# Eight-core attention and mixture-of-experts layer: values by head pairs, token gathers five blocks ahead, three sum tables, four buffers of the down weights

**Trace summary.** One profiled execution on the slowest core, in us unless ns is written; L12 is line 12 of the kernel. 1 busy time (PEld: TensorE's weight loads), 2 busy tenths in 40 slices (PEclk: granted clock), 3 DMA queues, 4 the chain that ended last, 5 costly groups with the idle time before them and its releaser, 6 DMA issues.

```text
span 2580.2 us, 31354 instructions; the slowest of 8 cores (2513.4 to 2580.2 us)
## 1 busy us (share of the span) xinstructions
PE 2015.9 (78%) x10291; PEld 943.8 (37%) x10480; DVE 696.0 (27%) x1291; ACT 662.3 (26%) x1241; POOL 802.3 (31%) x802
## 2 busy tenths in 40 slices
PE   4888888889699888986675777969697888777383
PEld 1444444434144333432232333424343434333231
DVE  0133333322733202020021122212132222212158
ACT  0344444421223020201102222313232322222131
POOL 1111111000700155651112344526263635434213
PEclk9877777889799999998898988979898988888787
DMA  9699999645993465758669998897999798898963
GB/s 156 132 216 184 175 175 163 115 71 101 105 115 58 64 140 113 149 107 169 138 153 201 219 195 161 163 206 147 194 169 216 136 216 176 158 205 176 171 230 126
DMA packets 139225, 404.14 MB, mean 157 GB/s; under 512 B 43360, under 2 KB 48880, under 8 KB 125120
## 3 DMA queue, kind: packets, MB, share of 16 engines
q0 software_dynamic: 108000, 334.11, 72.6%
q1 hardware_dynamic: 31072, 68.02, 8.3%
HBM read 955.24 MB, written 150.37 MB: 428 GB/s over the span
## 4 chain that ended last, share of the span: by engine, by line
DMA 42%; PE 34%; issue 9%; DVE 7%; POOL 4%; ACT 2%; another core or an unknown queue 1%; DVEq 0%; ACTq 0%; SPq 0%; POOLq 0%
DMA yl<-ysb,meta_i 23%; PE pA L504 7%; PE pA L341 5%; DMA dns<-dn 5%; PE pA L437 4%; DMA w2s<-w,widx 4%; DMA ups<-up 4%; PE pB L517 3%; DMA w1s<-w,widx 3%; PE pA L469 2%; DMA x0b<-xkv 2%; PE pA L547 2%; PE pC L517 1%; DVE sprob L978 1%
## 5 line engine op out<-in xcount | busy, mean ns | idle before, releaser
L547 PE MATMUL pA<-w1s,xT 128*128 128x512 bf16 x1479 | 376.6, 408 | 112.2 <-DMA w1s<-w,widx 108.0
L1289 POOL DMA_INDIRECT yl<-ysb,meta_i x95 | 158.7, 1670 | 529.9 <-DMA yl<-ysb,meta_i 418.3
L547 PEld LDWEIGHTS pA<-w1s,xT 128*128 128x128 bf16 x1520 | 152.9, 104 | 297.1 <-issue 161.1
L504 PE MATMUL pA<-x1b,ups 128*128 128x512 bf16 x1003 | 227.0, 384 | 29.8 <-DMA ups<-up 28.7
L560 PE MATMUL pC<-w2s,hT 128*128 128x512 bf16 x728 | 191.3, 417 | 65.2 <-DMA w2s<-w,widx 63.8
L560 PE MATMUL pB<-w2s,hT 128*128 128x512 bf16 x743 | 191.7, 411 | 60.7 <-DMA w2s<-w,widx 57.6
L768 ACT ACTIVATE hT<-pT 128x1024 bf16<-128x1024 bf16 x95 | 97.3, 1024 | 434.6 <-PE pT L535 434.6
L762 ACT ACTIVATE ubuf<-pA 128x512 f32<-128x512 f32 x190 | 113.5, 597 | 329.3 <-PE pA L547 329.3
L1057 DVE TENSOR_TENSOR hb<-ubuf 128x512 bf16<-128x512 f32 x190 | 128.5, 689 | 207.6 <-ACT ubuf L762 207.6
L517 PE MATMUL pB<-interb,dns 128*128 128x512 bf16 x502 | 124.2, 401 | 54.9 <-DMA dns<-dn 54.3
L504 PEld LDWEIGHTS pA<-x1b,ups 128*128 128x128 bf16 x1024 | 100.0, 99 | 156.4 <-issue 42.3
(11 more groups left out here) (205 smaller groups left out, 2746.6 us busy)
## 6 DMA issues: line engine op xcount, KB each, us to landing
b<-w POOLq DMA_DIRECT2D x64, 512.0 KB, 33.0
xst<-xs SPq DMA_DIRECT2D x95, 256.0 KB
ups<-up POOLq DMA_DIRECT2D x32, 512.0 KB, 7.0
dns<-dn POOLq DMA_DIRECT2D x64, 256.0 KB, 4.3
xs<-zero POOLq DMA_DIRECT2D x9, 1792.0 KB, 40.2
wqh<-wq POOLq DMA_DIRECT2D x16, 512.0 KB, 23.1
acc<-xkv SPq DMA_DIRECT2D x4, 2048.0 KB, 20.2
yl<-zero POOLq DMA_DIRECT2D x2, 4096.0 KB, 40.9
```

Of the source, the lines that this page charges most:

```text
L504: ins = t.matmul(pwin(b), ups[sl][:, c * 128:(c + 1) * 128], x1b[:, c * 1024 + w0:c * 1024 + w0 + 512], start=(c == 0), stop=(c == DC - 1))
L547: ins = t.matmul(pwin(b), xT[k % 2][:, lc * 128:(lc + 1) * 128], w1s[j][:, lc * 1024 + wi * 512:lc * 1024 + wi * 512 + 512], start=(lc == ...
L1289: g.indirect_dma_start(out=d_yl[k % NYL], out_offset=bass.IndirectOffsetOnAxis(ap=meta_i[:, 2 * n:2 * n + 1], axis=0), in_=ysb[k % NYB][:, ...
```

**Starting point.**

| stage (us from the start of the span) | length us | PE busy us | granted clock | DMA share | GB/s |
|---|---|---|---|---|---|
| latent, first projections 0 to 86 | 86 | 45.0 | 0.94 | 0.80 | 124 |
| heads 86 to 525 | 439 | 377.6 | 0.77 | 0.92 | 169 |
| output matrix, norm, fc1, routing 525 to 783 | 258 | 225.8 | 0.92 | 0.72 | 98 |
| shared part 783 to 1345 | 562 | 462.5 | 0.95 | 0.61 | 122 |
| expert blocks 1345 to 2445 | 1100 | 824.4 | 0.88 | 0.93 | 182 |
| tail 2445 to 2580 | 135 | 80.8 | 0.79 | 0.50 | 186 |

**Task.**

```python
# attention: 16 heads of 128, keys of the last 128 positions or the first 16
q = x @ Wq;  kv_latent = x @ Wkv            # D = 2048, L = 512
k = kv_latent @ Wk;  v = kv_latent @ Wv     # every head from the same latent
x = layernorm(x + softmax(mask(q @ k.T * scale)) @ v @ Wo)
# feed-forward: shared part of 4096, and 8 of 32 experts for each token
x_lat = x @ fc1_w.T                          # [T, 1024]
h = relu2(einsum('tl,eil->eti', x_lat, w1)) * cw.T[:, :, None]
y_lat = einsum('eti,eli->tl', h, w2)         # sum over the experts of a token
x = layernorm(x + relu2(x @ shared_up_w.T) @ shared_down_w.T + y_lat @ fc2_w.T)
```

**Patch.**

- Values: the projection of `v` is made for two heads at once, 256 columns instead of 128, and ten pieces of it are spread over the 16 steps of the two heads before. The query projection comes in halves, so that the steps are of nearly even length.
- Rows by token: the latent goes to memory by token (`xl`, 2 MB), the table `xs` is gone, with its zeroing during the heads and its 64 scattered writes during the shared part. A block gathers its rows from `xl` by an indirect DMA on GpSimd's queue, five blocks ahead; before, SyncE loaded them in order, three buffers deep. Rows of padding are skipped. To make room `xT` and `hT` have one buffer each.
- Three tables `yl` instead of two, each zeroed ahead and read in the tail; the add of block k-1 is issued ahead of the load of w2 for block k+4.
- `dns` has four buffers.
- In the tail VectorE makes all 32 output pieces; before, GpSimd made 10 of them. The sum of a tile of `yl` is two additions instead of one.

```diff
-NYL = 2
-ONGP = [2, 5, 8, 11, 14]
+NYL = 3
+NYT = 5
+NXB = 5
...
+PIECES = [[("k", 0), ("v", 0)], [("k", 1), ("v", 1)], [("k", 2), ("v", 2), ("v", 3)],
+          [("q", 0)], [("q", 1)], [("q", 2)], [("q", 3)], [("v", 4)]]
...
-                    ins = t.matmul(pwin(b)[0:tn, 0:128],
+                    ins = t.matmul(pwin(b)[0:tn, 0:256],
                                    kvb[:, lc * TH + t0:lc * TH + t0 + tn],
-                                   wvh[sl][:, lc * 128:(lc + 1) * 128],
+                                   wvp[h % 2][:, lc * 256:(lc + 1) * 256],
...
             for mo in range(DC):
-                sl = mo % 2
+                sl = mo % 4
                 b = pair(mo)
-                t.wait_ge(s_dn[sl], 16 * (S4 * 8 + mo // 2 + 1))
+                t.wait_ge(s_dn[sl], 16 * (S4 * 4 + mo // 4 + 1))
...
         routing(v)
+        for i in range(NXB):
+            v.memset(xst[i][:, :], 0.0).then_inc(s_const, 1)
...
         def y_sum(tt):
-            v.wait_ge(s_yt[tt], 16 * NYL)
+            y0, y1, y2 = yt[tt % NYT]
+            v.wait_ge(s_yt[tt % NYT], 16 * NYL * (tt // NYT + 1))
+            v.tensor_tensor(y0[:, :], y0[:, :], y1[:, :], ALU.add).then_inc(s_ysum, 1)
...
-            if h >= 3:
-                n0, n1 = NB * (h - 3) // 13, NB * (h - 2) // 13
-                g.dma_start(d_xs[:, n0:n1], zero[:, :].unsqueeze(1)
-                            .to_broadcast([128, n1 - n0, 1024])).then_inc(s_zero, 16)
-            if h in (2, 4):
+            if h in (2, 4, 6):
                 g.dma_start(d_yl[h // 2 - 1].rearrange("(p b) (h l) -> p (b h) l", p=128, h=2),
...
+        def load_x(k):
+            n = listed(k)
+            g.indirect_dma_start(
+                out=xst[k % NXB][:, :], out_offset=None, in_=d_xl,
+                in_offset=bass.IndirectOffsetOnAxis(ap=meta_i[:, 2 * n:2 * n + 1], axis=0),
+                bounds_check=last_tok, oob_is_err=False).then_inc(s_xst[k % NXB], 16)
+
         def send(c):
-            tt = c // 8
-            g.indirect_dma_start(
-                out=d_xs.rearrange("p n l -> (p n) l"),
-                out_offset=bass.IndirectOffsetOnAxis(ap=slots[:, c:c + 1], axis=0),
-                in_=xlt[:, tt * 1024:(tt + 1) * 1024], in_offset=None,
-                bounds_check=last_slot, oob_is_err=False).then_inc(s_xs, 16)
...
-                if mo >= 2:
-                    produced(g, ("dn", S4, mo - 2))
+                if mo >= 4:
+                    produced(g, ("dn", S4, mo - 4))
                 elif S4 > 0:
-                    produced(g, ("dn", S4 - 1, DC - 2 + mo))
+                    produced(g, ("dn", S4 - 1, DC - 4 + mo))
...
             produced(g, ("w1", k, 1))
             if k + NCH < NB:
                 load_w1(k + NCH)
+            if k + NXB < NB:
+                load_x(k + NXB)
             if k > 0:
-                produced(g, ("w2", k - 1))
+                add_y(k - 1)
                 if k - 1 + NCH < NB:
                     load_w2(k - 1 + NCH)
-                add_y(k - 1)
```

More of the change, by code:

```diff
@@ L43, in listed, with pieces, first_pieces @@
     return (k % NCH) * CHAIN + k // NCH
+PIECES = [[("k", 0), ("v", 0)], [("k", 1), ("v", 1)], [("k", 2), ("v", 2), ("v", 3)],
+          [("q", 0)], [("q", 1)], [("q", 2)], [("q", 3)], [("v", 4)]]
+def pieces(h, qt):
+    for kind, i in PIECES[qt]:
+        if kind == "v":
+            if h // 2 + 1 < NH // 2:
+                yield "v", h // 2 + 1, 5 * (h % 2) + i
+        elif h + 1 < NH:
+            yield kind, h + 1, i
+def first_pieces():
+    for i in range(3):
+        yield "k", 0, i
+    for tt in range(10):
+        yield "v", 0, tt
+    for i in range(4):
+        yield "q", 0, i
 def build_nc():
@@ L162, in build_nc @@
     ysb = [sb(f"ysb{i}", [128, 1024], F32, AB + 98304 + 4096 * i) for i in range(NYB)]
[L163 to L166, removed]
+    xst = [sb(f"xst{i}", [128, 1024], BF16, AB + 118784 + 2048 * i) for i in range(NXB)]
+    xT = sb("xT", [128, 1024], BF16, AB + 129024)
+    hb = sb("hb", [128, 1024], BF16, AB + 131072)
+    hT = sb("hT", [128, 1024], BF16, AB + 133120)
     assert AB + 135168 <= AEND
     yt = [[sb(f"yt{i}_{j}", [128, 1024], F32, AB + 32768 + 4096 * (NYL * i + j))
-           for j in range(NYL)] for i in range(NQT)]
+           for j in range(NYL)] for i in range(NYT)]
     ybf = [sb(f"ybf{i}", [128, 1024], BF16, AB + [122880, 124928, 131072, 133120][i])
@@ L215, in build_nc @@
     s_up = [sem("s_up0"), sem("s_up1")]
-    s_dn = [sem("s_dn0"), sem("s_dn1")]
+    s_dn = [sem(f"s_dn{i}") for i in range(4)]
     s_w1 = [sem(f"s_w1_{j}") for j in range(NCH)]
@@ L219, in build_nc @@
     s_pre = sem("s_pre")
+    s_xl = sem("s_xl")
     s_spill = [sem(f"s_spill{q}") for q in range(4)]
@@ L224, in build_nc @@
     s_xs = sem("s_xs")
-    s_xst = [sem(f"s_xst{i}") for i in range(3)]
+    s_xst = [sem(f"s_xst{i}") for i in range(NXB)]
     s_ys = [sem(f"s_ys{i}") for i in range(NYB)]
     s_meta = sem("s_meta")
-    s_yt = [sem(f"s_yt{i}") for i in range(NQT)]
+    s_yt = [sem(f"s_yt{i}") for i in range(NYT)]
     s_ysum = sem("s_ysum")
@@ L319, in proj @@
                                    start=(lc == 0), stop=(lc == LC - 1))
-            elif i < 13:
-                tt = i - 3
-                t0 = tt * 128
+                ins.then_inc(full[b], 1)
+            elif kind == "v":
+                t0 = i * 128
                 tn = min(128, TH - t0)
[L324 to L327, removed]
+                b = ["pA.0", "pA.1"][i % 2 if h == 0 else i % 5 < 3]
+                if i == 0:
+                    t.wait_ge(s_wv[h % 2], 16 * (h // 2 + 1))
+                take(b, ("v", h, i))
                 for lc in range(LC):
-                    ins = t.matmul(pwin(b)[0:tn, 0:128],
+                    ins = t.matmul(pwin(b)[0:tn, 0:256],
                                    kvb[:, lc * TH + t0:lc * TH + t0 + tn],
-                                   wvh[sl][:, lc * 128:(lc + 1) * 128],
+                                   wvp[h % 2][:, lc * 256:(lc + 1) * 256],
                                    start=(lc == 0), stop=(lc == LC - 1))
+                ins.then_inc(full[b], 1)
             else:
-                wi = i - 13
+                sl = h % 2
+                wi, part = i // 2, i % 2
                 w0 = wi * 512
                 b = ["pA.0", "pA.1"][wi]
-                if wi == 0:
+                if i == 0:
                     t.wait_ge(s_wq[sl], 16 * (h // 2 + 1))
-                take(b, ("q", h, wi))
-                for fc in range(DC):
+                if part == 0:
+                    take(b, ("q", h, wi))
+                for fc in range(8 * part, 8 * part + 8):
                     ins = t.matmul(pwin(b), wqh[sl][:, fc * 128:(fc + 1) * 128],
@@ L343, in proj @@
                                    start=(fc == 0), stop=(fc == DC - 1))
-            ins.then_inc(full[b], 1)
+                if part == 1:
+                    ins.then_inc(full[b], 1)
         def scores(h, qt):
@@ L379, in avpart @@
             take(b, ("av", h, qt))
-            if qt == 0:
-                evicted(("v", h, 8))
-                evicted(("v", h, 9))
+            if qt == 0 and h % 2 == 0:
+                evicted(("v", h // 2, 8))
+                evicted(("v", h // 2, 9))
+            vt, vc = vp[h // 2 % 2], h % 2 * 128
             evicted(("pt", h, qt))
-            t.matmul(pwin(b)[:, 0:128], vh[sl][:, qt * 128:(qt + 1) * 128],
+            t.matmul(pwin(b)[:, 0:128], vt[:, qt * 256 + vc:qt * 256 + vc + 128],
                      pTe[:, off:off + 128], start=True, stop=False)
-            t.matmul(pwin(b)[:, 0:128], vh[sl][:, (qt + 1) * 128:(qt + 2) * 128],
+            t.matmul(pwin(b)[:, 0:128], vt[:, qt * 256 + 256 + vc:qt * 256 + 384 + vc],
                      pTe[:, off + 128:off + 256], start=False, stop=False)
-            t.matmul(pwin(b)[:, 0:128], vh[sl][0:16, 1152:1280],
+            t.matmul(pwin(b)[:, 0:128], vt[0:16, 2304 + vc:2432 + vc],
                      pTe[0:16, off + 256:off + 384], start=False, stop=True
                      ).then_inc(full[b], 1)
-        for i in range(15):
-            proj(0, i)
+        for piece in first_pieces():
+            proj(*piece)
         for g in range(NH * NQT + 1):
@@ L398, in tensor_prog @@
                 transp((g - 1) // NQT, (g - 1) % NQT)
[L399 to L402, removed]
+            if g < NH * NQT:
+                for piece in pieces(g // NQT, g % NQT):
+                    proj(*piece)
             if g > 0:
@@ L648, in proj_out @@
                              AF.Copy).then_inc(done[b], 1)
[L649 to L654, removed]
+            elif kind == "v":
+                tn = min(128, TH - i * 128)
+                b = produced(s, ("v", h, i))
+                s.activation(vp[sl][0:tn, i * 256:(i + 1) * 256], pwin(b)[0:tn, 0:256],
                              AF.Copy).then_inc(done[b], 1)
-            else:
-                w0 = (i - 13) * 512
```

(53 more changed lines are left out.)

73 lines of the change are left out of this document (34 added, 39 removed).

**Predicted.** Four stages with different limits: TensorE's work in the heads, weight waits in the shared part, adds and nearly full DMA engines in the blocks. 2594 - 25 - 55 - 40 + 5 = 2479 us, stated as 2485 us, range 2425 to 2560.

**Outcome.** The edit saved 7.5% of the run time.

The changed kernel took 2420.57 us (median of 4 runs, 2393.21 to 2527.84), the kernel before 2592.57 us (4 runs). Two of the four runs of the changed kernel were disturbed, with one die at a lower clock, and are left out of the ratio, which is 0.925, interval 0.921 to 0.929. That is about 195 us less, where 109 us were forecast; by the medians of all runs it is 172 us less. The profiled execution took 2393.21 us, with a span of 2391.6 us on core 7, the slowest.

The account below looks back on a forecast made before the run.

Parts of the forecast that it names:

- The heads: forecast 25 us: Heads, TensorE busy 377.6 of 439 us: value products fall from about 74 to 42 us; 25 us taken off.
- The shared part: forecast 55 us: Shared part: four down-weight buffers and no scatters cut TensorE's waits for down and up weights; 55 of 97 us off.
- The expert blocks: forecast 40 us: Expert blocks: a third table, adds ahead of w2 loads and skipped padding rows cut waits and bytes; 40 us off.
- The forecast limit: Expert blocks: DMA engines 0.93 busy, so at most 7% of 1100 us, 77 us, unless bytes go.
- The tail: forecast 5 us more: Tail: 4 MB more read and eight sums of 1.2 us added, against faster VectorE writes; 5 us on.
- The strongest way to end slower: Expert blocks: software-queue gathers cost 60 us more engine time, adds delay w2; about 2620 us; slower given 0.07.

**Why the prediction was wrong.**

The main cause of the 195 us is two lifted limits. The four buffers of the down weights took 66.8 us out of the shared part: with two buffers put back alone it took 553.9 us in place of 487.1 us. The heads lost 66.4 us, because steps of even length and the end of the zeroing came together: with either taken back alone they took 440.7 and 435.1 us in place of 369.5 us. The prediction had 2485 us with a range from 2425 us, and the kernel took 2420.57 us.

**The heads: forecast 25 us, measured 66.4 us (435.9 to 369.5 us). This is the step that failed.** The forecast took its saving from the values: 640 products of 128 columns at 0.115 us, 74 us, become half as many at 0.13 us, 42 us. That 0.115 us was a mean over two clocks. In the kernel before the product took 0.114 us in the windows in which the granted clock was 0.50 and 0.079 us in those at 1.00, and most of the products fell into the first kind. With the values in narrow products again, all else as changed, one costs 0.080 us, 544 take 43.6 us where 272 wide ones take 42.1 us, and the heads take 368.9 us. So the one term that was priced is nothing, and TensorE's clock in the heads, which rose from 0.76 to 0.92 and shortened every product, had no term at all. TensorE was busy for 304.1 us of the heads in place of 376.6 us, while its idle time rose from 57.7 to 64.8 us. What raised the clock were two things that the forecast had as a side effect or not at all:

- The even steps. Before, five of the eight steps of a head held little but light pieces; TensorE's granted clock fell to 0.50 there, and the first part of the query product ran at half speed. With the uneven order put back into the changed kernel the heads took 440.7 us at a clock of 0.81 in place of 369.5 us at 0.92. The query product alone shows it: 435 ns before, 380 ns after, the same instruction.
- The zeroing. The forecast said that its end leaves a less busy DMA system, but gave that no time of its own; TensorE waited only 4.2 us for key weights in the heads. With the zeroing put back into the changed kernel the heads took 435.1 us, and TensorE waited 78.6 us for key weights on one core. So the 25 MB of zeros were a second limit of nearly the same length, hidden behind the first.

The busy share of the DMA engines does not show this limit. They were 0.96 to 1.04 busy in every stretch of 25 us from 111 to 486 us of the kernel before, but as busy in most of the heads of the changed kernel, with fewer bytes moved, and there TensorE waited only 25.1 us for weights. Two stretches of that kernel, core 7, one in which TensorE waits for key weights and one in which it waits for nothing from memory:

```profile
177.60:191.20 13.60, 1.76 (x7) 0.65 (x7) 1.28 (x6) 0.76 (x2) 1.64 (x2) 0.60 1.01 200
354.40:368.00 13.60, 12.71 (x89) 7.04 (x89) 6.32 (x27) 7.92 (x24) 1.47 (x3) 1.00 1.00 121
```

Neither part paid alone where it was tried. Even steps in the kernel before gave 14.4 us. Paired values without zeros but with uneven steps gave nothing: 440.7 us, where the kernel before has 435.9 us. A third part cannot be ruled out: the pairs also halve the number of pieces that ScalarE reads out (80 for 160) and change the order of their PSUM banks. The kernel before with even steps waited 26.8 us for such a bank in the heads, the changed kernel not at all, with wide or narrow products. With the zeros in place the pairs did not help, 435.1 us against 421.5 us without them; whether they do without the zeros was not tried.

In the Trainium skill, "TensorE: Matmul & The Clock Gate", section "HAM oscillation — how this bites in real kernels", the fall of the clock is tied to waits for DMA between bursts of products. The trace of the changed kernel agrees: in the stretch above with 1.76 us of work in 13.60 us the granted clock was 0.60. In the kernel before such waits are not what lowered it: apart from one wait of 4.2 us for weights the longest in the heads was 1.0 us, in these rows of its waits on core 2, 96 to 530 us (us in total, times, longest):

```profile
PE pT L369 <- DVE pbf L986: 18.3, 80, 0.5
PE pC L384 <- DVE pTe L969: 15.0, 27, 1.0
...
PE pA L329 <- ACT kh L647: 8.5, 15, 0.7
...
PE pA L316 <- DMA wkh<-wk: 4.2, 1, 4.2
```

The clock fell there in every head, with many short waits and small products. The width of the value products was not the reason: with 256 columns in uneven steps the clock in the heads was 0.81, with 128 columns in even steps it was 0.91.

**The shared part: forecast 55 us, measured 70.6 us (557.7 to 487.1 us).** The mechanism was right, the term mis-sized. The forecast held back 42 of 97 us of waits, for the next up weights and for the clock. It was right about the waits: TensorE's idle time fell by 52.7 us (89.7 to 37.0 us), and on the slowest core of each kernel it still waited 38 us for up and down weights. But the clock took nothing back: it gave. TensorE's busy time fell from 466.1 to 449.6 us, 16.5 us that had no term, with the clock from 0.95 to 0.97 on those cores.

**The expert blocks: forecast 40 us, measured 38.8 us (1039.8 to 1001.0 us).** The size was right, partly by luck. The forecast put all of it on waits and bytes. Measured, about half is idle time (223.8 to 204.9 us), and that is the third table: with adds over two tables the idle time was 224.0 us again and the blocks took 1019.5 us. The other half is TensorE's busy time, 816.0 to 795.3 us, which the forecast did not name: on core 2 the products with w1, which before often followed a wait for w1, took 376.6 us and now 344.6 us for the same 1479 records, while the small transposes of the rows, which follow the new wait, went only from 57.3 to 65.1 us. That half stays with two tables (798.5 us). That it comes from what follows the wait is a reading of these lines, and no run isolates it. The order of add and w2 was worth 0 to 15 us. The forecast limit, a DMA system already 0.93 busy, fits the trace: the DMA engines are now 0.97 busy on core 2 and 1.00 on core 7, and TensorE's waits for w1 and w2, 195.8 us in 990 us of the kernel before, of which the forecast counted 143 us, stand again as 198.7 us for gathered rows. That the gathers stand behind the weights in the same queue is argued, not shown.

**The tail: forecast 5 us more, measured 2.8 us less (166.4 to 163.6 us).** That is no difference: the same tail took 166.4 and 163.5 us in two kernels with the old form and 163.6 to 165.7 us with the new one. VectorE's pieces of output became shorter without GpSimd beside it: the first of the two operations took 1018 ns in the mean before and 685 ns after, so 32 of them take 21.9 us where 22 took 22.4 us.

**The strongest way to end slower** was engine time for the gathers of 60 us. The DMA share of the blocks did rise, as said above, but the blocks became shorter. Over the whole kernel the software queue took no more time, 77.4% of 2391.6 us in place of 72.6% of 2580.2 us, with 317.61 MB in place of 334.11 MB, as the zeros had gone from it.

**What to carry to other kernels.**

A mean duration read at a lowered granted clock is not the price of an instruction: before a saving is worked out from it, look at the clock in short windows, and ask whether the work around it, not the instruction, sets its length. When waits go, ask also which products followed them, since those can become shorter too (TensorE's busy time fell by 16.5 us in the shared part and 20.7 us in the blocks here). Two limits can hide one another: a change that touches both can gain several times what one alone would (66.4 us here, against 14.4 us). Neither a DMA share near 1.0 nor the absence of waits for DMA tells which bytes are a limit; taking the bytes out, or putting them back, does. Where waits for weights stand beside half-idle DMA engines, as at 0.61 here, a deeper set of buffers can give back most of the wait.

**What the runs showed of the hardware.**

- The clock fell to its lower level without a long wait: in the heads before it left 1.00 in a stretch in which TensorE was busy 2.58 of 3.40 us, with short waits; in the changed kernel a stretch with 2.19 of 2.90 us, the same share, kept 1.00. The share of busy time in one stretch did not tell which way the clock went.
- The 128-column product of the values took 0.114 us in windows at a granted clock of 0.50 and 0.079 us at 1.00, in the same kernel: half the clock did not double it.
- At a granted clock of 0.91 products of 128 columns took 0.080 us each and products of 256 columns 0.155 us (43.6 us for 544, 42.1 us for 272), so that halving their number by doubling their width saved 1.5 us in 43.6.
- VectorE's operation of 512 elements in float32 took about 1.75 us beside GpSimd's operations of the same kind and 0.69 us in the same tail once GpSimd had ended. The means of the line were 1018 ns there and 685 ns in the kernel in which GpSimd made no pieces.
- 16 DMA engines 1.00 busy moved 121 GB/s in one stretch of the heads and 200 GB/s, at 1.01, in another.
